# Feed-forward products of a fused S4 and linear layer, issued as two halves of 256 columns

### What does this kernel compute?

```python
# x: (2, 8192, 4096), K: the S4 kernel made from the state matrices
x = layernorm(x + causal_convolution(x, K) + D[0] * x)
base_out = einsum('bsi,oi->bso', x, W) + b            # 4096 x 4096 products, the bulk
gates    = softmax(einsum('bsi,ei->bse', x, Wr))      # 4 experts
proj_r   = einsum('bsi,eri->bser', x, A)              # rank 8 for each
lora_out = einsum('bser,eor->bseo', proj_r, Bm)
out = layernorm(x + base_out + einsum('bse,bseo->bso', gates * 2.0, lora_out))
```

### What was edited?

Every block but the first of a tile is issued as two half blocks of 256 columns of the same bank: 32 products of columns 0 to 255 and their two closing products, then the same for columns 256 to 511. Each stationary operand is loaded once per half. The semaphore pe_o is raised by the last product of the second half. The first block of a tile keeps its closing products at 512 columns.

```diff
-                        if not (os == 0 and tb == 0):
+                        if os == 0 and tb == 0:
+                            T.matmul(ps[bi][0:128, 0:512], onesrb[0:1, :], biasrb2[0:1, os * 512:(os + 1) * 512],
+                                     start=False, stop=False)
+                            T.wait_ge(v_sp, t + 1)
+                            T.matmul(ps[bi][0:128, 0:512], sprojb[:, tb * 128:(tb + 1) * 128],
+                                     bmtb[:, os * 512:(os + 1) * 512], start=False, stop=True).then_inc(pe_o, 1)
+                            continue
+                        for hf in range(2):
+                            h0, h1 = hf * 256, hf * 256 + 256
                             for it in range(NCH):
-                                T.matmul(ps[bi][0:128, 0:512],
+                                T.matmul(ps[bi][0:128, h0:h1],
                                          r1b[:, it * TT + tb * 128:it * TT + (tb + 1) * 128],
-                                         wtb[par][:, it * 512:(it + 1) * 512], start=(it == 0), stop=False)
-                        T.matmul(ps[bi][0:128, 0:512], onesrb[0:1, :], biasrb2[0:1, os * 512:(os + 1) * 512],
-                                 start=False, stop=False)
-                        T.wait_ge(v_sp, t + 1)
-                        T.matmul(ps[bi][0:128, 0:512], sprojb[:, tb * 128:(tb + 1) * 128],
-                                 bmtb[:, os * 512:(os + 1) * 512], start=False, stop=True).then_inc(pe_o, 1)
+                                         wtb[par][:, it * 512 + h0:it * 512 + h1], start=(it == 0), stop=False)
+                            T.matmul(ps[bi][0:128, h0:h1], onesrb[0:1, :],
+                                     biasrb2[0:1, os * 512 + h0:os * 512 + h1], start=False, stop=False)
+                            T.wait_ge(v_sp, t + 1)
+                            last = T.matmul(ps[bi][0:128, h0:h1], sprojb[:, tb * 128:(tb + 1) * 128],
+                                            bmtb[:, os * 512 + h0:os * 512 + h1], start=False, stop=True)
+                        last.then_inc(pe_o, 1)
```

### What did one profiled run look like?

How to read it: one execution, slowest core, us unless ns; L and a number is a source line. 1 busy time by engine, 2 the same in 40 slices (tenths; PEclk the granted TensorE clock), 3 DMA queues, 4 the chain that set the end, 5 groups by cost and what they waited for, 6 DMA issues and landing times.

```text
span 1795.1 us, 15312 instructions; the slowest of 8 cores (1762.9 to 1795.1 us)
## 1 busy us (share of the span) xinstructions
PE 1363.4 (76%) x5908; PEld 563.1 (31%) x5908; DVE 343.6 (19%) x598; ACT 278.8 (16%) x588; POOL 58.5 (3%) x83
## 2 busy tenths in 40 slices
PE   0155556059958666979999997899999979999950
PEld 0125522013323222323444432244444323444420
DVE  3321000050000000533100023520000543100034
ACT  1032246000000000630000027000000730000000
POOL 3000000000000000000000000000000000000000
PEclk9995569579978888978999999799999988999985
DMA  5000029922999997263724507074252344533205
GB/s 100 0 12 6 1 14 128 189 104 34 196 194 179 198 202 169 34 201 109 266 94 187 141 1 224 35 258 158 123 161 74 65 170 152 223 129 153 94 0 187
DMA packets 72925, 222.81 MB, mean 124 GB/s; under 512 B 10821, under 2 KB 60085, under 8 KB 68470
## 3 DMA queue, kind: packets, MB, share of 16 engines
q0 software_dynamic: 58544, 154.10, 35.9%
q1 hardware_dynamic: 14310, 67.73, 11.2%
HBM read 205.32 MB, written 67.43 MB: 152 GB/s over the span
## 4 chain that ended last, share of the span: by engine, by line
PE 58%; another core or an unknown queue 14%; DMA 11%; DVE 7%; ACT 4%; issue 3%; POOL 1%; SPq 0%; DVEq 0%; ACTq 0%; POOLq 0%
PE ps L844 40%; DMA wtb<-WT 4%; DMA uTb<-uT 4%; PE ps L815 3%; PE ps L819 2%; PE ps L847 2%; PE ps L850 1%; DMA o<-outf 1%; DVE bnbuf L654 1%; PE ps L767 1%; PE ps L423 1%; PE ps L768 1%; DMA scr<-col 1%; PE ps L788 1%
## 5 line engine op out<-in xcount | busy, mean ns | idle before, releaser
L844 PE MATMUL ps<-wtb,r1b 128*128 128x512 bf16 x3968 | 895.8, 385 | 74.2 <-DVE wtb L647 74.2
L844 PEld LDWEIGHTS ps<-wtb,r1b 128*128 128x128 bf16 x3968 | 382.3, 99 | 580.1 <-issue 151.3
L756 ACT CAST scr<-ps 128x512 bf16<-128x512 f32 x64 | 36.8, 589 | 989.8 <-PE ps L850 831.7
L709 DVE CAST scr<-ps 128x512 bf16<-128x512 f32 x64 | 43.1, 690 | 585.9 <-PE ps L850 585.4
L654 DVE BATCH_NORM_STATS2 bnbuf<-scr 128x6 f32<-128x512 bf16 x128 | 88.9, 694 | 13.4 <-DVE scr L709 0.7
L647 DVE TENSOR_TENSOR wtb<-wtb,eyeb 128x128 bf16<-128x128 bf16 x32 | 5.1, 221 | 376.0 <-DMA wtb<-WT 376.0
L665 DVE TENSOR_SCALAR outf<-scr,bnagg,sigcol 128x1024 f32<-128x1024 bf16 x64 | 51.6, 812 | 122.1 <-DMA o<-outf 121.3
L803 PE MATMUL ps<-m_row,onesr 1*128 1x512 f32 x8 | 8.2, 1121 | 76.4 <-ACT statrow L740 76.4
L815 PE MATMUL ps<-r1b,catb 128*36 128x512 bf16 x128 | 53.9, 421 | 15.9 <-DVE r1b L693 15.9
L767 PE MATMUL ps<-r1b,onescb 128*1 128x512 bf16 x128 | 49.2, 384 | 12.8 <-ACT uTb L734 12.2
L819 PE MATMUL ps<-wtb,r1b 128*128 128x512 bf16 x128 | 53.4, 417 | 0.0
(11 more groups left out here) (683 smaller groups left out, 787.0 us busy)
## 6 DMA issues: line engine op xcount, KB each, us to landing
wtb<-wscr POOLq DMA_DIRECT2D x24, 4096.0 KB, 14.0
wtb<-WT POOLq DMA_DIRECT2D x8, 4096.0 KB, 54.4
wscr<-wtb SPq DMA_DIRECT2D x8, 4096.0 KB, 20.4
o<-outf SPq DMA_DIRECT2D x64, 512.0 KB, 3.8
uTb<-uT POOLq DMA_DIRECT2D x16, 1024.0 KB, 13.7
g<-cvb_re POOLq DMA_DIRECT2D x1, 1024.0 KB, 7.3
g<-cvb_im POOLq DMA_DIRECT2D x1, 1024.0 KB, 10.2
catb<-CatA POOLq DMA_DIRECT2D x1, 288.0 KB, 8.5
```

Source lines behind the costliest of these rows:

```text
L709: V.tensor_copy(scr_of(tb, os), ps[(os * 4 + tb) % 8][0:128, 0:512]).then_inc(v_ev, 1)
L844: T.matmul(ps[bi][0:128, 0:512], r1b[:, it * TT + tb * 128:it * TT + (tb + 1) * 128], wtb[par][:, it * 512:(it + 1) * 512], start=(it == 0 ...
```

### What were the times without the change?

| what | us |
| --- | --- |
| median of 3 runs | 1793.85 (1790.65 to 1803.67) |
| span of the profiled execution, slowest core | 1795.1 |
| other cores, shortest span | 1762.9 |
| TensorE busy with matmuls | 1363.4 (76% of the span) |
| TensorE busy with weight loads (they overlap matmuls) | 563.1 (31%) |
| VectorE, ScalarE busy | 343.6, 278.8 |
| products of the blocks (line 844), busy | 895.8, 3,968 instructions |
| the two closing products (lines 847 and 850), busy | 50.0 and 49.0, 128 instructions each |

### What was expected?

TensorE was taken to bound the feed-forward blocks of tiles 1 to 3, the weights' arrival tile 0; 0.19 + 0.13 = 0.32 us per block x 97 = +31 us, 1794 + 31 = 1825; forecast 1824 us, range 1808 to 1850.

### Faster or slower?

Run time went up by 1.4%.

The kernel with halved blocks took 1816.05 us (median of 4 runs), the kernel before beside it 1797.66 us: a ratio of 1.0136, 95% interval 1.008 to 1.0192, slower. The ratio is that of the fast runs, while the two medians are over all runs and lie 18.4 us apart (1.0102). On the time before of 1793.85 us the ratio is +24 us (14 to 34 by the interval), where +31 was forecast.

The account below looks back on a forecast made before the run.

Parts of the forecast that it names:

- two loads per block lie bare: At a block's closing products, two weight loads aren't hidden; the second half's closing products add two more, +0.19 us per block.
- 2 ns for each of the 64: Fixed cost allowed for each of a block's 64 halved products, their loads just fitting beneath the matmuls: +0.13 us per block.
- The upper side of the range: Load plus hand-over not fitting beneath 256 columns: each 10 ns between starts costs 62 us; range up to 1850 us.
- The way to not slower: Exposed loads overlapped behind shorter matmuls, fixed part hidden: 64 halves take what 32 wholes did, 1795 us; within 1%: 0.12.
- added time of the first tile's blocks: Tile 0, bound by the weights' arrival (TensorE 64.79 us busy of 100, DMA share 1.03): added matmul time vanishes in gaps.
- 4 blocks at its end: Some 4 blocks at the end of tile 0 counted as exposed beside 3 x 31, making 97.
- Nothing was given back: Evictions don't start earlier, since the semaphore rises only after the second half; no time returned.
- 0.32 us x 97 blocks: Sum over the exposed feed-forward blocks: +0.32 us each, 4% of a block, +31 us for the kernel.

### Why was the prediction right?

**The main cause.** The change costs 0.29 us in each of the 93 blocks that TensorE bounds (a block: the 32 products of one PSUM bank with its two closing ones, 7.55 us before), some 27 us. Most of it, 0.21 us, comes from the second pair of closing products. With only the closing products split and the 32 products left whole, the kernel took 1.0106 of the time before (interval 1.007 to 1.0141) and a block 7.76 us instead of 7.55. What makes a closing pair dear is that its stationary operands have 1 and 32 rows (their height) between products of 128: on the way from 128 rows to 1, and from 32 back to 128, the next matmul starts 0.10 us late, which is the duration of a weight load that no running matmul hides. With all closing products of the changed kernel padded to 128 rows by zeros, a block fell from 7.84 to 7.42 us, four times 0.10, and the kernel took 0.9834 of the time before (0.9742 to 0.9927), halves and all. The blocks account for 11.4 us of that, 0.6%; of the rest a part is the spread between executions and some 6 us stay unexplained, so the block and not the ratio is the evidence. The prediction's reading of the profile before, that two loads per block lie bare and that two more would (+0.19 us), was right in place and nearly in size (+0.21).

**The halves of the products.** The prediction allowed 2 ns for each of the 64, +0.13 us per block. With the products alone halved a block took 7.63 us, +0.08, and the kernel 1.000 of the time before (0.9963 to 1.0038). Products of 512 columns start 0.216 us apart, of 256 columns 0.1095, of 128 columns 0.056: a fixed part of 2.6 ns per added instruction (0.082 us / 32; in quarters 0.242 us / 96 = 2.5), paid 32 more times, not 64. This term was mis-sized: the 0.216 already held one fixed part, which was counted again. With the prediction's own numbers, 64 x 0.109 - 32 x 0.216 is 0.06 us, not 0.13. The Trainium skill, "TensorE: Matmul & The Clock Gate", section "Back-to-back issue gap", gives N / 2.4 + 2.5 ns at the upper clock, as the gap of isolated matmuls. By that formula 256 columns would take 109.2 ns, an estimate; the trace shows 109.5 in a steady stream. The same section's figures for a sustained stream, about 81 ns at 128 columns and 131 at 512, are not what is measured here (56 and 216).

**The two rivals.** The upper side of the range stood for the fear that a load of 99 ns wouldn't fit beneath 107 ns of streaming. There was no such edge, at 256 columns or at 128. In quarters of 128 columns, where a product streams for some 54 ns (a quarter of 0.216 us), products still started 0.056 us apart, and the kernel took 1817.52 us in one run. The duration of a load in the trace is not the least distance between loads, so it doesn't say how many columns are needed to hide one. The way to not slower, that shorter matmuls would hide the bare loads and the fixed part, didn't come about either: with the closing products alone halved each pair still cost its 0.2 us.

**What is hidden.** The prediction had the added time of the first tile's blocks vanish under the arrival of the weights, and this held as far as can be seen: there TensorE is busy 65 us of 100 with the DMA share at 1.01. As the mean over the cores, the stretch from the first tile's layer norm to the second's gained 0.8 us against 7.4 to 9.7 in each later tile. These are single executions, and in those of the kernels with only the products or only the closing products halved this stretch was 4.6 and 3.0 us shorter than before, so the spread is larger than the 0.8. The 4 blocks at its end that the prediction counted as exposed (4 x 0.29 = 1.2 us) can't be told from that spread. Nothing was given back either, since the banks are handed over once per block as before.

**The sum.** Forecast were 0.32 us x 97 blocks = 31 us; the blocks cost 0.29 x 93 = 27, the mean over the cores rose by 27.6 (1779.1 to 1806.7 us, one execution each), and the slowest core by 24 us, by the ratio. The 0.32 came close to 0.29 in part by luck: the closing pair was put 0.02 us too low and the halved products 0.05 too high. That the kernel is slower is clear of the noise; that it is slower by over 1%, which had a chance of 0.85, is likely and not certain, since the interval reaches from 1.008 to 1.0192. The slowest core also carries the spread of its setup and first tile (in one profile of the kernel before, the cores' ends lie 32 us apart), which makes it a blunter gauge than the blocks.

### What carries over to other kernels?

Splitting a matmul into narrower ones costs little by itself where the stationary operands have the same height: 2.6 ns per added instruction here, down to 128 columns. Look at what comes along with the split: every group of low closing products (here of 1 and 32 rows) between products of 128 rows costs a bare load on the way in and one on the way out, 0.2 us together, visible as an idle time in the row of the weight load and as a longer distance to the next start. Such products belong together and once per bank, or are padded with zero rows to the height of their neighbours where the memory is there anyway; the padding took a block with two pairs from 7.84 to 7.42 us.

### What did the runs show of the hardware?

A weight load is hidden under a running matmul of the same height (128 rows after 128, 0.1095 us apart at 256 columns) and bare when the height goes from 128 rows to 1 or 32, or from either back to 128 (0.10 us each). No other heights were tried. The Trainium skill, "TensorE: Matmul & The Clock Gate", section "Part 3: Packing small matmuls — row/col tiling", says in its list of what overlaps that loads overlap running matmuls only when the row group differs. The paragraph before that list also names a load into the background weight buffer. The list alone doesn't fit this trace: with the same 128 rows loads and matmuls overlap, and from 128 rows to fewer or back they don't. Which buffer a load went to, no trace here shows. From 1 row to 32 the load was hidden (0.12 us from bias product to closing product at 256 columns), and so it was from 32 to 1 with the bias product at the block's start (0.22 us at 512 columns); both lie in the first 32 rows.

In the kernel before, the interleaved products of the first block show a load bare without any change of rows, where the stationary operands alternate between 36 and 128 columns:

```profile
1142.28 0.09 PEld L815 LDWEIGHTS ps<-r1b,catb 128*36 128x36 bf16 x1 [0.23 <-issue]
1142.60 0.10 PEld L819 LDWEIGHTS ps<-wtb,r1b 128*128 128x128 bf16 x1 [0.23 <-issue]
```

They start 0.32 us apart at a granted clock of 1.00, 0.10 more than products of 512 columns among themselves. No run here separated that case.
